# A deformable-convolution stage whose four bilinear corners are added on TensorE instead of VectorE, with a new order inside each tile

## The diff under test

The four corners are no longer added on VectorE in tiles 54 to 195: for each of the five regions TensorE runs four transposes that accumulate in PSUM, straight from `part`, so 20 instead of 5. `part` gets two buffers, and `scale` waits for the transposes of two tiles ago instead of the last sum. In tiles 0 to 53 the reduction remains. To make room, `tap` now lies on `lgates` and `ldts` (not in use then), `ati` on `over`, and `lmid` on the buffer `lt1`.

The order changes too. TensorE's preparation is split into `middle`, called inside `tile` between spread_b and spread_c of the first unit (the convolution, the first offset product of a slot, the offset transposes, the first half of the image's transposes), and `prepare`, still behind the tile. `after_c` is spread_c, then gather_y, then the chain, and is called for both units in their own tile. `grow` moves one slot earlier, into the tile of its convolution, and `place` too. The chain's steps are set to other units, over 16 instead of 12, `project_u` is split into two halves, and the last normalisation multiplies by the inverse deviation after the projection (`out_scale` becomes part of `finish`, `out_average` part of `out_last`, on the other half of `ps_f`).

```diff
             def scale(T):
                 i = T % RQ
                 dve.wait_ge(gathered[i], (16 * K2) * (T // RQ + 1))
-                dve.wait_ge(reduced, START + T)
+                if T >= 2:
+                    dve.wait_ge(turned, START + T - 1)
                 dve.wait_ge(spread, START + T + 1)
...
             def corners(T):
                 e = T % 2
-                dve.wait_ge(scaled, START + T + 1)
-                if units(T):
-                    dve.tensor_tensor(part[:, 0:2], part[:, 0:2], part[:, 2:4], ALU.add).then_inc(halved, 1)
-                    dve.wait_ge(halved, START + T - FIRST + 1)
-                if T >= 2:
-                    dve.wait_ge(turned, START + T - 1)
-                if units(T):
-                    ins = dve.tensor_tensor(tap[e][:], part[:, 0], part[:, 1], ALU.add)
-                else:
-                    ins = dve.tensor_reduce(tap[e][:], part[:].rearrange("p s k c -> p k c s"), AX_X, ALU.add)
-                ins.then_inc(reduced, 1)
+                if T < INTRO:
...
+                    dve.tensor_reduce(tap[e][:], part[e][:].rearrange("p s k c -> p k c s"), AX_X, ALU.add)\
+                       .then_inc(reduced, 1)
...
             def turn(T):
                 e = T % 2
-                pe.wait_ge(reduced, START + T + 1)
                 pe.wait_ge(copied, START + T)
                 pe.wait_ge(added, START + T)
+                if T < INTRO:
+                    pe.wait_ge(reduced, START + T + 1)
+                else:
+                    pe.wait_ge(scaled, START + T + 1)
                 for r in range(NPR + 1):
                     taps_r = slice(2 * r, 2 * r + 2) if r < NPR else slice(K2 - 1, K2)
                     out = ps2[:, r, :] if r < NPR else ps1
-                    ins = pe.transpose(out, tap[e][:, taps_r, :].rearrange("p k c -> p (k c)"), ident[:])
+                    if T < INTRO:
+                        ins = pe.transpose(out, tap[e][:, taps_r, :].rearrange("p k c -> p (k c)"), ident[:])
+                    else:
+                        for y in range(4):
+                            ins = pe.matmul(out, part[e][:, y, taps_r, :].rearrange("p k c -> p (k c)"), ident[:],
+                                            start=(y == 0), stop=(y == 3), is_transpose=True)
                 ins.then_inc(turned, 1)
...
             def after_scan(V):
                 if V + 1 < NUNIT:
                     spread_b(V + 1)
-                chain(V)
 
             def after_c(V):
-                gather_y(V)
                 if V + 1 < NUNIT:
                     spread_c(V + 1)
+                gather_y(V)
+                chain(V)
 
             def tile(T):
-                own = units(T)
-                before = units(T - 1)
+                own, later = units(T), prepared_in(T)
                 if T:
                     project(T - 1)
-                if before:
-                    after_c(before[-1])
                 if own:
                     after_scan(own[0])
-                if own[1:]:
+                if later:
+                    middle(*later)
+                if own:
                     after_c(own[0])
                 turn(T)
                 if own[1:]:
                     after_scan(own[1])
+                    after_c(own[1])
```

More of the change, by code:

```diff
@@ L745, in stage_flow @@
         quad = [s_.sb(f"quad{i}", [TS, K2, 4 * CH]) for i in range(RQ)]
-        part = s_.sb("part", [TS, 4, K2, CH])
-        tap = [s_.sb(f"tap{i}", [TS, K2, CH]) for i in range(2)]
+        part = [s_.sb(f"part{i}", [TS, 4, K2, CH]) for i in range(2)]
         smp2 = [s_.sb(f"smp2{i}", [P, NPR, TS]) for i in range(2)]
@@ L836, in stage_flow @@
                                        "closed"))
-        l_outp, l_outk, l_avep, l_outl, l_outr, l_xn, l_last, l_final = (
-            s_.sem("l_" + x) for x in ("outp", "outk", "avep", "outl", "outr", "xn", "last", "final"))
+        l_outp, l_outk, l_avep, l_outl, l_outr, l_xn,  l_final = (
+            s_.sem("l_" + x) for x in ("outp", "outk", "avep", "outl", "outr", "xn", "final"))
         l_in = [s_.sem(f"l_in{i}") for i in range(3)]
@@ L843, in stage_flow, with program @@
         NLOAD = 15
-        def program(add_up, prepare, tile, normal, set_up, intro):
+        def program(add_up, prepare, tile, normal, set_up, intro, middle=lambda q, h, s: None):
             for s in range(4):
@@ L849, in program @@
             for s in range(NF):
+                middle(0, 0, s)
                 prepare(0, 0, s)
@@ L881, in slot_at, with prepared_in @@
             return NSEQ * (b // 2) + NF * (b % 2) + s if b >= 0 else -1
+        def prepared_in(T):
+            q, r = divmod(T, NSEQ)
+            b, s = 2 * q + r // NF, r % NF
+            return ((b + 1) // 2, (b + 1) % 2, s) if r < 2 * NF and b + 1 < NB else None
         def units(T):
@@ L1134, in prepare @@
                     pad(q, 0, h)
-                if 2 <= s <= 8:
-                    grow(q, h, s - 2)
+                if 1 <= s <= 7:
+                    grow(q, h, s - 1)
                 if s == 8:
@@ L1455, in normal, with middle @@
                       .then_inc(l_cvec, 1)
-            def prepare(q, h, s):
+            def middle(q, h, s):
                 if 1 <= s <= 7:
                     conv(q, h, s - 1)
-                if s == 8:
-                    pair(order(q, 1 + h), slot_at(q, 1 + h, s))
                 if 11 <= s <= 14:
                     offset(q, h, 2 * (s - 11))
-                    if s < 14:
-                        offset(q, h, 2 * (s - 11) + 1)
                 if 15 <= s <= 16:
@@ L1469, in prepare @@
                     turn_x(q, h, 2 * (s - 17))
+            def prepare(q, h, s):
+                if s == 8:
+                    pair(order(q, 1 + h), slot_at(q, 1 + h, s))
+                if 11 <= s < 14:
+                    offset(q, h, 2 * (s - 11) + 1)
+                if 17 <= s <= 18:
                     turn_x(q, h, 2 * (s - 17) + 1)
@@ L1616, in intro @@
                 if i == 6:
-                    project_u(0)
+                    project_u(0, range(4))
                 if i == 7:
@@ L1651, in tile @@
                     after_scan(own[1])
+                    after_c(own[1])
             pe.wait_ge(consts, START + 16 * (NLOAD + 1))
-            program(add_up, prepare, tile, normal, set_up, intro)
+            program(add_up, prepare, tile, normal, set_up, intro, middle)
             project(NTILE - 1)
-            if units(NTILE - 1):
-                after_c(units(NTILE - 1)[-1])
             out(NCK - 1)
-            out_average(NCK - 1)
             out_last(NCK - 1)
@@ L1836, in out_root @@
                 own = image_rows(X)
+                other = upper if own.start == 0 else lower
                 act.wait_ge(l_avep, START + X + 1)
-                act.activation(t2[own, :], ps_f[own, :], ACT.Ln, bias=eps[own]).then_inc(l_outl, 1)
+                act.activation(t2[own, :], ps_f[other, :], ACT.Ln, bias=eps[other]).then_inc(l_outl, 1)
                 act.wait_ge(l_outl, START + X + 1)
```

140 lines of the change are left out of this document (70 added, 70 removed).

## The program it belongs to

```python
v00 = gather(y0i, x0i)
...
sampled = v00 * (1 - wy) * (1 - wx) + v01 * (1 - wy) * wx + v10 * wy * (1 - wx) + v11 * wy * wx
sampled = sampled * mask[..., None]
...
return jnp.einsum('bkhwc,ock->bohw', sampled, w2)
```

## Baseline

| | |
|---|---|
| median of three runs | 6297.99 us |
| the profiled execution | 6302.32 us |
| its span in the profile | 6300.5 us |
| granted TensorE clock, mean over the span | 0.814 of full |
| TensorE, VectorE, ScalarE, POOL busy | 75%, 79%, 41%, 74% |
| DMA | 799.89 MB, 127 GB/s |

### Its profile

The page is one execution under the profiler, slowest core; times in us unless marked ns, Lnnn a source line. Parts: engine busy times, 40 slices in busy tenths (PEclk is TensorE's granted clock), DMA queues, the critical chain, the costliest instruction groups (busy, mean ns, idle before and its releaser), DMA issues. The chain is left out here.

```text
span 6300.5 us, 56610 instructions
## 1 busy us (share of the span) xinstructions
PE 4721.9 (75%) x15116; PEld 2456.9 (39%) x15116; DVE 4967.0 (79%) x4643; ACT 2610.0 (41%) x4324; POOL 4670.0 (74%) x3300
## 2 busy tenths in 40 slices
PE   3777546565777777777776468888888888888887
PEld 2656523332333433333343224444444444444443
DVE  5889626776576766767677559999999999999998
ACT  2222111111322223232222157667666676666765
POOL 1777617777575666657567459999999999999997
PEclk8788766556666676767766589999999999999999
DMA  6666623435232333224233335444454444444443
GB/s 166 135 133 134 133 74 104 123 104 157 77 106 75 105 112 92 87 74 121 75 107 100 88 109 170 152 157 160 151 169 147 165 159 150 164 155 156 159 151 120
DMA packets 370244, 799.89 MB, mean 127 GB/s; under 512 B 195728, under 2 KB 238832, under 8 KB 365620
## 3 DMA queue, kind: packets, MB, share of 16 engines
q1 hardware_dynamic: 284116, 563.11, 29.9%
q0 software_dynamic: 84672, 231.32, 12.1%
q10 hardware_dynamic: 1120, 1.61, 0.1%
HBM read 717.22 MB, written 56.07 MB: 123 GB/s over the span
## 5 line engine op out<-in xcount | busy, mean ns | idle before, releaser
L1002 POOL DMA_INDIRECT fl_quad<-table,fl_idx x1764 | 1805.0, 1023 | 1023.6 <-issue 496.0
L2742 POOL TENSOR_TENSOR ma_hc<-ma_h,ma_cc 128x784 f32<-128x784 f32 x896 | 1647.9, 1850 | 205.4 <-DVE ma_h L2643 177.6
L2287 PE MATMUL ma_bank<-ma_hc,ident 128*128 128x392 f32 x3584 | 1335.0, 494 | 9.4 <-POOL ma_hc L2742 7.0
L2643 DVE TENSOR_TENSOR_SCAN ma_h<-ma_da,ma_state,ma_bank 128x784 f32<-128x784 f32 x672 | 1241.0, 1847 | 87.0
L2512 ACT ACTIVATE ma_da<-ma_dt,ma_a_neg 128x784 f32<-128x784 f32 x896 | 829.8, 943 | 240.6 <-DVE ma_h L2643 158.7
L2630 DVE TENSOR_TENSOR ma_bank<-ma_dtu,ma_bank 128x784 f32<-128x784 f32 x896 | 860.5, 960 | 75.9 <-PE ma_bank L2274 75.0
L2287 PEld LDWEIGHTS ma_bank<-ma_hc,ident 128*128 128x128 f32 x3584 | 616.4, 189 | 393.3 <-POOL ma_hc L2742 32.3
L1480 PE MATMUL fl_bank<-ident,fl_tap 128*128 128x128 f32 (+1 forms) x980 | 228.9, 391 | 638.3 <-DVE fl_xres L1188 585.7
L2274 PE MATMUL ma_bank<-ma_bc,ma_sel 96*128 96x512 bf16 (+1 forms) x1792 | 450.5, 333 | 329.6 <-DVE ma_h L2643 314.5
L1164 DVE TENSOR_TENSOR fl_part<-fl_quad,fl_bank 128x2304 f32<-128x2304 f32 x196 | 497.0, 2536 | 200.3 <-DMA fl_quad<-table,fl_idx 194.5
L1309 DVE TENSOR_TENSOR fl_lhc<-fl_lh,fl_bank 128x448 f32<-128x448 f32 x224 | 138.9, 620 | 476.8 <-PE fl_bank L1577 474.8
(11 more groups left out here) (314 smaller groups left out, 7772.1 us busy)
## 6 DMA issues: line engine op xcount, KB each, us to landing
ma_cc<-c_rows SPq DMA_DIRECT2D x448, 784.0 KB, 4.2
mx_win<-flat SPq DMA_DIRECT2D x64, 878.0 KB, 10.4
fl_quad<-table,fl_idx POOLq DMA_INDIRECT x1764, 2.7
table<-fl_xt SPq DMA_DIRECT2D x64, 392.0 KB
mx_mask<-in_c_mask SPq DMA_DIRECT2D x56, 294.0 KB, 4.5
ma_xs<-ma_x SPq DMA_DIRECT2D x56, 196.8 KB, 5.4
ma_xs<-ma_x SPq DMA_DIRECT2D x56, 196.5 KB, 6.0
mx_xf<-flat SPq DMA_DIRECT2D x8, 816.0 KB, 15.8
```

What stands on the lines that cost most here:

```text
L1002: gp.indirect_dma_start(quad[i][:, kk, :], None, table, bass.IndirectOffsetOnAxis(ap=idx[i][:, kk:kk + 1], axis=0))\
L2287: ins = pe.matmul(ps_y[:, t, :], ident[:], hc[:, n % RH, at], start=False, stop=(n == DS - 1))
L2643: dve.tensor_tensor_scan(h[:, i % RH, :], da[:, i % RH, :], ps_bu[i % 2], before, ALU.mult, ALU.add).then_inc(scand, 1)
L2742: gp.tensor_tensor(hc[:, i % RH, :], h[:, i % RH, :], cc[:, i % (NGRP * GRP), :], ALU.mult)\
```

## On the chip

The edit saved 5.6% of the run time.

The changed kernel takes 5946.59 us, the median of four runs (5943.41 to 5952.16), against 6299.76 for the kernel before in the same comparison: a ratio of 0.944, with a 95% interval from 0.9424 to 0.9457. It is 353 us faster. The forecast was 6071, 227 us faster, with a range from 5910 to 6250. The profiled execution took 5943.41 us for a span of 5941.6.

What follows compares the result with a forecast made beforehand. VectorE and TensorE waiting for each other in turn bound the 135 tiles with state-space units. Savings of 213 us (112 preparation tiles), 2 (23 bare) and 12 (intro), together 227 off 6298.0, gave 6071; range 5910 to 6250.

Steps and rivals of the forecast that it cites:

- with a cooled clock: Flow stage: added transposes cool TensorE's clock, 16.7 us a tile with 5% waits, 6520 us; chance 0.04.
- double transposes: 135 tiles: accumulating transposes take two instructions each, 2.3 us a tile more than forecast, 6380 us; chance 0.03.
- a TensorE at today's clock: 112 preparation tiles at clock 0.68: TensorE never quite waiting, 6280 us (chance 0.09), or waiting 15%, 6440 us (0.05).
- the fourth rival: Flow stage: 20 cold transposes take 4.4 us a tile and the other work runs at 0.6, 6520 us; chance 0.04.
- the tiles called "VectorE's": Statistics and offset-transpose tiles: they lose VectorE's 2.06 us each, less a bit for new waits, to 39 and 55 us.
- Near 0.75 over the 135 tiles: Expected sign: TensorE's granted clock over the tiles that carry state-space units, with above 0.8 in the convolutions.
- the gather floor of 11.3 us: POOL's gather queue: nine issues take 11.29 us, taken as the floor for every tile.
- Convolutions at 11.7 to 14.5 us: Convolution tiles: spread of time a tile given for the forecast's own range, 5980 to 6180 us; the forecast took 12.9.
- gathers bound everywhere: 135 tiles: gathers become the bound at 11.29 us a tile, some 400 us less with the intro, 5900 us; chance 0.15.
- its own counter-argument: Against gathers binding everywhere: the offset tiles, four in 24, have TensorE, ScalarE, TensorE in series.
- VectorE that waits for spread_b as long as it did for spread_c: Sign of being wrong: VectorE's wait for spread_b reaching that for spread_c before, 474.8 us.
- new short waits: Expected sign: VectorE waits briefly at times_b, where it needs spread_b; no size given.

Runs made afterwards that it cites:

- experiment 10: Kernel before, with only gather_y of a unit and spread_c of the next moved to the end of their own tile: 6080.6 us, ratio 0.9643.
- experiment 9: Kernel before, plus 15 useless identity transposes a tile ahead of TensorE's wait for VectorE's sums, from tile 54 on: 6146.6 us, ratio 0.9754.
- experiment 6: Changed kernel's order with VectorE adding and five transposes, plus 15 useless identity transposes a tile ahead of the wait for VectorE's sums: 6003.3 us.
- order (1): Changed kernel with its new order, but VectorE adding the corners in all tiles and five transposes a tile: 5987.8 us, ratio 0.9507.
- adding (3): Kernel before in its own order, with only the corners added by 20 accumulating TensorE transposes from tile 54 on: 6028.4 us.
- experiment 8: Changed kernel, but VectorE adds the corners in convolution and offset tiles from tile 59 on, with five transposes there (the mixed kernel): 5936.2 us, ratio 0.9427.
- experiment 7: Changed kernel with all of TensorE's preparation behind the tile again, and grow and place a slot later, as before: 5957.0 us.
- experiment 4: Changed kernel with eight gathers a tile instead of nine from tile 54 on: 5908.2 us.
- experiment 5: Changed kernel with the 20 accumulating transposes of a tile done twice, in tiles 54 to 195: 6191.0 us.

## Looking back

### Why the prediction was right, and where it was short

**The direction and the mechanisms held.** The loop between VectorE and TensorE was the bound (VectorE never waited for a gather), and spread_c's place was its largest single piece: experiment 10 shows 222 us for that alone. VectorE lost what was counted: 1145.7 to 924.9 us in 112 tiles, 1.97 a tile where 2.06 was forecast. Its wait at times_c came to 52 us (forecast: below 150). The transposes are one instruction each, 0.112 us hot and 0.215 cold (0.117 and 0.22). TensorE's hot work, as busy time times clock, is 1133.6 x 0.88/112 = 8.9 us a tile (9.3). The rivals with a cooled clock, with double transposes and with a TensorE at today's clock are out. The page's rule beside the fourth rival ("TensorE: Matmul & The Clock Gate" of the Trainium skill, section PE-mode transpose) says that transposes don't bring the full clock; here the measurement decides against it, since adding nothing but transposes took the clock from 0.68 to 0.86 in experiment 9 and from 0.77 to 0.87 in experiment 6.

**The sum was 126 us short.** The mean spacing of `scale` over the slots of tiles 59 to 170 (two have no slot) shows where, and the three runs with one part alone show by what:

| slots | tiles | before | filler (9) | order (1) | adding (3) | after | forecast | after less forecast |
|---|---|---|---|---|---|---|---|---|
| convolution | 28 | 15.06 | 13.36 | 11.34 | 13.07 | 12.12 | 12.9 | -22 us |
| statistics | 13 | 14.70 | 14.05 | 12.21 | 12.46 | 11.15 | 13.0 | -24 |
| offsets | 20 | 17.78 | 15.11 | 13.17 | 15.18 | 14.55 | 14.5 | +1 |
| offset transposes | 20 | 15.51 | 14.14 | 12.99 | 12.40 | 12.17 | 13.75 | -32 |
| bare (19 to 23, 0) | 29 | 12.00 | 11.18 | 11.06 | 10.46 | 10.06 | 11.33 | -37 |

(The forecast is the prediction's figure for the stretch divided by its tiles.)

- *The wait in the tiles called "VectorE's".* The statistics and the offset transposes were given VectorE's 2.06 us a tile, less a bit for new waits, and nothing for the wait at times_c that the new order takes away. They lost 3.55 and 3.34. The order alone, with VectorE's sums kept, takes 2.49 and 2.52 off them, at granted clocks of 0.64 and 0.68 (0.70 and 0.64 before): they were held by the loop, not by VectorE's work.
- *The clock.* "Near 0.75 over the 135 tiles" was measured as 0.88 in tiles 59 to 170 and 0.83 behind. The prediction let the clock rise in the convolutions and by half in the offsets only, and kept 0.4 us a convolution for cold stretches, where 1.00 was granted in the block above. Experiment 9 prices it: 156 us by itself, of which some 100 lie in those two kinds of tile; to the statistics and the offset transposes it gives 0.65 and 1.37 us a tile.
- *The floor.* Bare tiles were held at the gather floor of 11.3 us, tile by tile. Among the preparation tiles they run at 10.06, and VectorE never waits for a gather there. With three gather buffers POOL can issue while a dense tile holds up TensorE and VectorE, and the light tiles behind it use what has been gathered in advance. Over an image the mean is 1327.85/112 = 11.86 a tile, 0.6 above the nine issues of 1.25. What had to be compared with the floor was the sum, not each slot.

The table shows one thing more: in the convolutions and the offsets the order alone is faster than the changed kernel, 49 us in 48 tiles. There fifteen more transposes cost more than VectorE's sums did, which is what experiment 8 makes use of; elsewhere the adding on TensorE gains more than that back.

Two smaller terms: the intro gave 24 us where 12 were counted, 16 of them from the convolution ahead of the transposes (experiment 7); and the 23 bare tiles 9.4 where 2 were (the order alone, which keeps VectorE's sums beside the gathers, has 269.9 us there against 255.2).

Two workings do not come out of their own figures. Convolutions at 11.7 to 14.5 us are -1.2 to +1.6 us in 7 x 112/24 tiles, so 6032 to 6123 and not 5980 to 6180; the measured time lies below either. And by rows 9 the offsets were as busy as the convolutions (58.48 of 72.95 us, 86.63 of 109.1) at 0.56 against 0.80, so these rows do not show the higher clock where TensorE is fuller, as the prediction reads them; experiment 9 shows that filling its waits raises it.

**The rival "gathers bound everywhere"** (5900, chance 0.15) was nearer to the time than the forecast. It is true in the bare tiles at the end and not in the others (experiment 4); there it is its own counter-argument, TensorE, that holds the last 0.6 us a tile (experiment 5). The forecast's "VectorE that waits for spread_b as long as it did for spread_c", listed as a sign of being wrong, came to two thirds in size (317 us against 475; "new short waits" it was not, with 11.8 us at the longest) and meant nothing for the sign: VectorE had slack to wait in.

**What stays open.** How the order's remaining 90 us divide between the spread chain and the preparation was not tried. A clearly faster kernel was not found: the mixed one is 10 us below, within the overlap of the intervals.

### What to carry to other kernels

When two engines wait for each other in turn, price a change by the wait that it takes away and by the clock, not by the work alone. TensorE filled with useless transposes in the place where it would have stood idle made this kernel 2.5% faster; the same filler behind the wait cost time, and where TensorE was full at the high clock already it gained nothing. Parts of a change that shorten the same loop do not add up; measure the distance to the next floor first (here 398 us above the gathers' pace), as that is what all of them together can win. And hold a floor against the sum over the tiles that the buffers join, not against each tile.

### What the runs showed of the hardware

- The granted clock of tiles 59 to 170 rose from 0.68 to 0.86 by 15 transposes a tile that feed nothing (experiment 9), and TensorE was busy 1203.6 us instead of 1238.3 although it executed 1681 instructions more.
- Transposes that accumulate in PSUM run as plain ones do: 20 take 2.40 us at the full clock and 4.50 at the lower, five plain ones 0.74 and 1.30.
- A gather issue of 0.95 us took 2.30 beside VectorE's 1.90 us padded copy (L1058). That agrees with "SBUF — State Buffer" of the Trainium skill, section Who interferes with whom, which counts tensor_scalar among VectorE's operations that can keep POOL waiting. The half-sum does it too: 1.65 us beside its 1.35. Both issues end 0.81 us after VectorE's instruction.
